# Turning the row maxima on TensorE: an fp32 transpose of 8 columns against an fp32r product with 128 columns of weights

## Chip, cores, metric

One core of a Trainium2 chip runs the whole program in one launch. The metric is the device time in microseconds, as the median of several executions.

## What is computed

Two layers of a macaron network on x of 8 x 256 tokens by 512 features: a half feed-forward block, a mixing block and a half feed-forward block in each. All the work that this change touches lies in the attention of the second layer, with 128 heads over 256 tokens in 8 batches:

```python
def _L1_attn_ref(x, Wq_down, Wq_up, Wq_rope, Wkv_down, Wk_up, Wv_up, Wk_rope, Wo):
    c_q = x @ Wq_down
    c_kv = x @ Wkv_down
    q_c = (c_q @ Wq_up).reshape(b, s, N_HEADS, HEAD_DIM)
    q_r = (x @ Wq_rope).reshape(b, s, N_HEADS, ROPE)
    k_c = (c_kv @ Wk_up).reshape(b, s, N_HEADS, HEAD_DIM)
    v_c = (c_kv @ Wv_up).reshape(b, s, N_HEADS, HEAD_DIM)
    k_r = x @ Wk_rope
    scores = (jnp.einsum('bqhd,bkhd->bhqk', q_c, k_c) + jnp.einsum('bqhd,bkd->bhqk', q_r, k_r)) / scale
    attn = jax.nn.softmax(scores, axis=-1)
    out = jnp.einsum('bhqk,bkhd->bqhd', attn, v_c)
    return out.reshape(b, s, N_HEADS * HEAD_DIM) @ Wo
...
x = x + _L1_attn_ref(_layernorm(x, axis=-1), ...)
```

The softmax subtracts a row maximum. Where the kernel takes that maximum from, and how it brings it from a column of partitions into a row, is what the change is about.

## The kernel before, in words

The program has four parts that follow each other: the first layer and the first feed-forward block of the second (from the start to about 560 us), the projections of the attention (to about 650 us), the attention itself (to about 2260 us), and the output projection with the last feed-forward block. Matrices are held as a high and a low half in fp32r, so that a product is three TensorE passes: high by high, low by high, high by low (`split_products`, L53 to L55).

The attention is a software pipeline over 256 units. A unit is a pair of heads with one group of 512 tokens (two batches of 256). In step k each engine works at several units: TensorE makes the queries of unit k, the maxima of unit k-1, the turned maxima of unit k-2, the scores of unit k-3, and in every second step the products with the values for the units k-6 and k-5. There are 33 turns of 8 steps, the last of which only drains the pipeline; the first two and the last two are written out, the rest is a loop whose waits take their values from registers. Each engine has its own program and waits for counting semaphores. The order on TensorE within a step is written out by hand in `pe_step`:

1. maxima(0) and maxima(1) of unit k-1: two products each at L1248, weights 72 rows x 128 columns (queries), 256 moving columns (keys), fp32r. They give approximate scores, of which only the row maxima are used.
2. the first half of the queries of unit k: six products at L53 to L55 with 512 columns each, weights 128x128.
3. in even steps the products with the values, called PV below: 32 products at L1283 with 256 columns, weights of 32 columns (bf16), four side by side in four groups of columns of the array.
4. the turn of unit k-2, called T below, at L1292: the 128x8 tile of maxima is the weights, the 128x128 identity moves, and the result is 8x128 in PSUM.
5. maxima(2) and maxima(3) of unit k-1, four products at L1248.
6. the second half of the queries, then eight products for the scores of unit k-3 at L1310 and L1311, with 512 columns.

Around T: VectorE reduces each of the four maxima blocks to two columns of `MXS` (`reduces`, L1359) and signals `maxed`. T waits for four such signals, and for the exponentials of an older unit, since its result (`TR`) borrows the first columns of the PSUM that the scores use. VectorE then reads `TR` at L1378, negates it, adds a constant and writes the row `NM` (8x128), SyncE copies `NM` into row 88 of the moving operand `X1` (L1143), and the scores of the next step contain the negative maximum as one more row of their contraction. ScalarE takes the exponentials and casts them to fp16 (L1335, L1339), GpSimd makes the low half (L1180).

```python
            if active(i, k, 2):
                wait_unit(pe, m["maxed"], i, k, 2, 4, 4)
                wait_unit(pe, m["exps"], i, k, 4, 2, 1)
                nc.tensor.transpose(TR, MXS[:, k % 2, :], ident[:, :]).then_inc(m["max_t"], 1)
            if active(i, k, 1):
                maxima(2)
                maxima(3)
```

In a profile a product on TensorE is two records: the load of the weights (LDWEIGHTS, engine PEld) and the product (MATMUL, engine PE), both with the line of the product.

Of the kernel before, what the change touches and what calls it, by code (L numbers as in the profile page):

```python
# [5 lines left out]
F32 = mybir.dt.float32  # L6
F32R = mybir.dt.float32r
# [3 lines left out]
ALU = mybir.AluOpType  # L11
# [3 lines left out]
P = 128  # L15
# [6 lines left out]
S = 256  # L22
# [23 lines left out]
LIFT = math.log(16.0) / SC  # L46
# [11 lines left out]
def build(nc, x, wT, mwT, maskT, a_er, b_er, coef, scal, bias, ffw, wdown, wqu, wku, wvu, wrope, wo, out):  # L58
    ctx = ExitStack()
    with ctx:  # L60
        def sem(name):
            return ctx.enter_context(nc.semaphore(name))

        def sbuf(stack, name, shape, dt):
            return stack.enter_context(nc.sbuf_tensor(name, shape, dt))
# [12 lines left out]
        def bank(n):  # L78
            return psum[:, 512 * n:512 * n + 512]


        ident = sbuf(ctx, "ident", [P, P], F32)
# [45 lines left out]
        set_b = ExitStack()  # L128
# [2 lines left out]
        X1 = sbuf(set_b, "X1", [P, G, 2, GW], F32R)  # L131
        OSB = sbuf(set_b, "OSB", [P, 2, S], F32)
        VR = sbuf(set_b, "VR", [P, 2 * GT, 2, HD], F32)
        MXS = sbuf(set_b, "MXS", [P, 2, 8], F32)
        NM = sbuf(set_b, "NM", [8, 2, P], F32R)
        sbuf(set_b, "b_gap", [P, 176], F32)
        XAH = sbuf(set_b, "XAH", [P, DC, TOK], F32R)
        XAL = sbuf(set_b, "XAL", [P, DC, TOK], F32R)
        K1 = sbuf(set_b, "K1", [P, TOK], F32R)
# [196 lines left out]
        def inverse_root(pool, s, n):  # L336

            pool.wait_ge(s["var"], n + 1)
            if n > 0:
                pool.wait_ge(s["normed"], GT * n)  # L340
            nc.gpsimd.tensor_tensor(rstd[:, :], veps[:, :], minus_half[:, :], ALU.pow).then_inc(s["rstd"], 1)  # L341
# [372 lines left out]
        def project_pool(pool):  # L714
            pool.wait_ge(sp1["w_loaded"], 16 * 7)
            nc.gpsimd.tensor_scalar(b_wdh[:, :, :], b_wd[:, :].rearrange("p (c n) -> p c n", c=DC), 1.0, 1.0, ALU.mult,
                                    ALU.mult).then_inc(sp1["wd_high"], 1)
            for n in range(3):
                nc.gpsimd.tensor_scalar(b_uph[n], b_up[n], 1.0, 1.0, ALU.mult, ALU.mult).then_inc(sp1["up_high"], 1)
            inverse_root(pool, sb, 1)  # L720
            split_rope(pool, 0, 0, 0, 0)
            pool.wait_ge(m["wr_low"], 1)
            nc.gpsimd.memset(K1[ROPE:96, :].bitcast(F32), 1.0).then_inc(m["ones"], 1)
            pool.wait_ge(m["ones"], 1)
            nc.gpsimd.memset(VST[:, :, :, :], 0.0).then_inc(m["vst_init"], 1)
            pool.wait_ge(m["vst_init"], 1)
            nc.gpsimd.memset(values(0, NT)[:, :, :, :, NV], 1.0).then_inc(m["vst_init"], 1)
            for g in range(2, G):
                inverse_root(pool, sb, g)

        def values(t0, t1):

            return VST[:, t0:t1, :, 0:OR].rearrange("p t h (d e) -> p t h d e", e=NTERM)
# [170 lines left out]
        def project_pe(pe):  # L904
# [66 lines left out]
        m = dict((n, sem("m_" + n)) for n in (  # L971
            "ones", "x_zero", "vst_init", "wraw_loaded", "wr_high", "wr_low", "q_ps", "q_high1", "q_high", "q_low",
            "mx_ps", "maxed", "max_t", "neg_max", "waited", "scores", "exps", "p_high", "p_low", "vst", "pv", "pv_out"))
# [6 lines left out]
        ST = (psum[:, 0:1024], psum[:, 1024:2048])  # L980
        MX = (bank(4), bank(5))
        QR = bank(6)
        AUX = bank(7)
        PVO, TR = AUX[:, 0:S], ST[0][0:8, 0:P]


        sc = dense_sems("c_", NORM + FFN)
# [104 lines left out]
        def steps(eng, step):  # L1092

            for i in range(2):
                for k in range(TURN):
                    step(eng, i, k)
            with eng.Fori(2, TURNS - 1) as i:
                for k in range(TURN):
                    step(eng, i, k)
            for i in (TURNS - 1, TURNS):  # L1100
                for k in range(TURN):
                    step(eng, i, k)
# [111 lines left out]
        def split_rope(pool, i, k, w, n):  # L1214
            pool.wait_ge(m["wraw_loaded"], (n + 1) * 16)
            if not isinstance(i, int) or TURN * i + k > 0:
                pool.wait_ge(m["q_ps"], count(i, k, 0, 1, 0))
            pool.sem_inc(m["waited"], 1)
            nc.gpsimd.tensor_scalar(WRH[:, w, :], WRAW[:, w, :], 1.0, 1.0, ALU.mult,
                                    ALU.mult).then_inc(m["wr_high"], 1)  # L1220
            pool.wait_ge(m["wr_high"], n + 1)
            nc.gpsimd.tensor_tensor(WRL[:, w, :], WRAW[:, w, :], WRH[:, w, :], ALU.subtract).then_inc(m["wr_low"], 1)
# [16 lines left out]
        def pe_step(pe, i, k):  # L1239
# [32 lines left out]
            if active(i, k, 5) and k % 2 == 0:  # L1272
# [4 lines left out]
                for kt in range(2):  # L1277
                    for half_p in (PH, PL):
                        for h in range(2):
                            for j in range(4):  # L1280
# [5 lines left out]
                                                        start=(kt == 0 and half_p is PH and h == 0),  # L1286
                                                        stop=(kt == 1 and half_p is PL and h == 1))
                last.then_inc(m["pv"], 1)
            if active(i, k, 2):
                wait_unit(pe, m["maxed"], i, k, 2, 4, 4)  # L1290
                wait_unit(pe, m["exps"], i, k, 4, 2, 1)
                nc.tensor.transpose(TR, MXS[:, k % 2, :], ident[:, :]).then_inc(m["max_t"], 1)  # L1292
            if active(i, k, 1):
                maxima(2)
                maxima(3)
# [57 lines left out]
        def dve_step(dve, i, k):  # L1353
            tg = k % G

            def reduces(js):
                for j in js:
                    wait_unit(dve, m["mx_ps"], i, k, 1, 4, j + 1)
                    nc.vector.tensor_reduce(MXS[:, (k - 1) % 2, 2 * j:2 * j + 2],  # L1359
                                            MX[j % 2].rearrange("p (q n) -> p q n", q=2), AXX,  # L1360
                                            ALU.max).then_inc(m["maxed"], 1)

            if active(i, k, 1):
                wait_unit(dve, m["max_t"], i, k, 3, 1, 1)
                reduces((0, 1))
            if k == 0 and from_turn(i, 2):
                for n in (1, 2):
                    invert_terms(dve, i - 1, n)
            if active(i, k, 5) and k % 2 == 0:
                a = (k - 6) % G // 2  # L1370
                dve.wait_ge(m["pv"], pairs_of(i, k - 5))
                if active(i, k, 9):
                    dve.wait_ge(sums_out[a], i * (TURN // G * 16) + ((k - 10) // G + 1) * 16)
                nc.vector.tensor_copy(OSB[:, a, :], PVO).then_inc(m["pv_out"], 1)
            if active(i, k, 2):
                wait_unit(dve, m["max_t"], i, k, 2, 1, 1)
                wait_dma(dve, row_in, i, k, 4, 16)
                nc.vector.tensor_scalar(NM[:, k % 2, :], TR, -1.0, LIFT, ALU.mult, ALU.add).then_inc(m["neg_max"], 1)  # L1378
            if active(i, k, 1):
                reduces((2, 3))  # L1380
            if k == 1 and from_turn(i, 2):
                invert_terms(dve, i - 1, 3)
            if k == 7 and from_turn(i, 1):
                invert_terms(dve, i, 0)
            if active(i, k, 0):
                wait_unit(dve, m["q_high1"], i, k, 0, 1, 1)
                nc.vector.tensor_tensor(X2[0:ROPE, tg, 0, :], QR[0:ROPE, :], X1[0:ROPE, tg, 0, :], ALU.subtract)  # L1387
                wait_unit(dve, m["q_high"], i, k, 0, 1, 1)
                nc.vector.tensor_tensor(X2[0:ROPE, tg, 1, :], QR[ROPE:P, :], X1[0:ROPE, tg, 1, :],
                                        ALU.subtract).then_inc(m["q_low"], 1)  # L1390
# [104 lines left out]
        with nc.Block() as block:  # L1495
            @block.sync
            def _(sp):
                sp.dma_start(WRAW[:, 0, :], wrope[0]).then_inc(m["wraw_loaded"], 16)
                project_sync(sp)
                sp.wait_ge(m["ones"], 1)  # L1500
                steps(sp, sync_step)
                out_sync(sp)

            @block.gpsimd
            def _(pool):
                project_pool(pool)
                pool.wait_ge(m["vst_init"], 2)
                pool.wait_ge(sp1["v_out"], NT)
                steps(pool, pool_step)
                out_pool(pool)  # L1510

            @block.vector
            def _(dve):
                project_dve(dve)
                steps(dve, dve_step)
                out_dve(dve)

            @block.scalar
            def _(act):
                project_act(act)  # L1520
                steps(act, act_step)
                out_act(act)

            @block.tensor
            def _(pe):
                project_pe(pe)

                pe.wait_ge(sp1["v_out"], NT)
                pe.wait_ge(sp1["ex_low"], NEX * G)
                pe.wait_ge(sp1["k_low"], G)  # L1530
                steps(pe, pe_step)
                out_pe(pe)

# [54 lines left out]
```

## Time and profile before

| what | us |
|---|---|
| median of 3 runs | 2704.89 |
| lowest and highest run | 2703.8, 2707.94 |
| the profiled execution | 2707.09 |
| its span, first to last instruction | 2705.0 |

The profile is of one execution. Its page gives the busy time of each engine, the span in 40 slices, the chain of work that ended last and the costliest groups of instructions. Besides the page, the trace answers for a stretch of time: the timeline lists instructions in order of time (start, duration, engine, line, operation, operands and shapes, and in brackets idle time ahead of them; equal neighbours are merged with a count, and their duration is then from the first start to the last end). Starts in it are rounded to 0.01 us. Matmuls are pipelined, so that records of neighbours overlap: what a product costs its successors is read from the distance of starts, not from its duration.

### The profile page before, as it was taken

The numbers are of one execution on the slowest core, as the hardware profiler recorded it, in microseconds if no ns is written. First come the engines' busy times: TensorE is split into PE (matmuls) and PEld (weight loads), VectorE is DVE, ScalarE is ACT, GpSimd is POOL, SyncE is SP. The second block draws the span as 40 slices with busy tenths as digits, with TensorE's granted clock in tenths as the row PEclk, the third lists the DMA queues.
The fourth block names the chain that finished last, engine by engine and source line by source line (L and its number), as shares of the span: only waits on it lengthen the run. The fifth ranks groups of instructions, "written<-read, shape, count | busy, mean of one in ns | idle before, by whom it ended". The sixth has DMA issues, their size and how long they took to land.

```text
span 2705.0 us, 54319 instructions
## 1 busy us (share of the span) xinstructions
PE 2636.8 (97%) x16052; PEld 2139.0 (79%) x16052; DVE 1576.4 (58%) x2761; ACT 1611.3 (60%) x1984; POOL 1648.6 (61%) x1452
## 2 busy tenths in 40 slices
PE   7999999987999999999999999999999999899999
PEld 5878888865788888888888888888888887788887
DVE  6772222255677777777777777777777773322222
ACT  2331222155888888888888888888888884121221
POOL 2442000010899999999999999999999996710000
PEclk9999999998999999999999999999999998899999
DMA  3112000035333333333433433333433337500000
GB/s 136 48 58 78 16 16 0 16 134 197 84 95 92 96 94 96 96 90 96 102 87 95 99 88 98 97 88 97 100 91 93 98 91 221 167 32 0 16 16 16
DMA packets 122153, 224.93 MB, mean 83 GB/s; under 512 B 23666, under 2 KB 50290, under 8 KB 121715
## 3 DMA queue, kind: packets, MB, share of 16 engines
q1 hardware_dynamic: 121570, 223.71, 30.7%
q8 instruction: 31, 0.51, 0.1%
q10 hardware_dynamic: 528, 0.52, 0.1%
q14 instruction: 24, 0.19, 0.0%
HBM read 103.55 MB, written 52.43 MB: 58 GB/s over the span
## 4 chain that ended last, share of the span: by engine, by line
PE 74%; DMA 1%; ACT 1%; DVE 1%; POOL 1%; issue 0%; ACTq 0%; SPq 0%; POOLq 0%; DVEq 0%
PE psum L53 14%; PE psum L54 13%; PE psum L55 13%; PE psum L1248 9%; PE psum L1311 9%; PE psum L1310 9%; PE psum L1283 5%; PE psum L1292 1%; POOL PL L1180 0%; DMA exq<-X 0%; PE psum L356 0%; DMA att_n<-b_xn 0%; PE psum L938 0%; DVE X L808 0%; DMA X<-x_mid 0%
## 5 line engine op out<-in xcount | busy, mean ns | idle before, releaser
L1180 POOL TENSOR_TENSOR PL<-PB,PH 128x1024 f16<-128x1024 f32 x512 | 1088.4, 2146 | 81.9 <-ACT PH L1339 81.9
L1359 DVE TENSOR_REDUCE MXS<-psum 128x2 f32<-128x512 f32 x1024 | 656.9, 682 | 32.2 <-PE psum L1248 5.5
L1339 ACT CAST PH<-PB 128x1024 f16<-128x1024 f32 x512 | 535.9, 1047 | 44.0
L1335 ACT ACTIVATE PB<-psum 128x1024 f32<-128x1024 f32 x512 | 523.4, 1022 | 14.9 <-PE psum L1311 7.3
L53 PE MATMUL psum<-XAH,WRH 128*128 128x512 f32 x1024 | 411.8, 402 | 1.0 <-ACT VA L899 0.7
L1311 PE MATMUL psum<-X,K 128*128 128x512 f32 x1024 | 409.3, 400 | 0.0
L1310 PE MATMUL psum<-X,K 89*128 89x512 f32 x1024 | 407.6, 398 | 0.6 <-DVE NM L1378 0.6
L54 PE MATMUL psum<-XAH,WRL 128*128 128x512 f32 x1024 | 404.3, 395 | 0.0
L55 PE MATMUL psum<-XAL,WRH 128*128 128x512 f32 x1024 | 402.2, 393 | 0.0
L491 ACT ACTIVATE SG<-psum 128x512 f32<-128x512 f32 x88 | 52.6, 598 | 513.6 <-PE psum L55 513.6
L341 POOL TENSOR_TENSOR rstd<-veps,minus_half 128x4 f32<-128x4 f32 x24 | 26.0, 1082 | 542.9 <-DVE veps L328 523.5
L1248 PE MATMUL psum<-K,X 72*128 72x256 f32 x2048 | 349.0, 293 | 6.7 <-ACT X L1349 3.8
L511 DVE TENSOR_TENSOR HF<-psum,SG 128x512 f32<-128x512 f32 x88 | 60.9, 692 | 479.0 <-ACT SG L491 479.0
L1248 PEld LDWEIGHTS psum<-K,X 72*128 72x128 f32 x2048 | 295.8, 190 | 50.1 <-ACT X L1349 5.9
L1387 DVE TENSOR_TENSOR X<-psum,X 64x512 fp32r<-64x512 f32 x256 | 174.7, 682 | 200.1 <-ACT X L1348 200.1
L1348 ACT CAST X<-psum 64x512 fp32r<-64x512 f32 x256 | 148.5, 580 | 231.3 <-PE psum L55 231.3
L53 PE MATMUL psum<-XTH,WH 128*128 128x512 f32 x704 | 274.9, 390 | 3.2 <-DVE XTL L378 3.2
L54 PE MATMUL psum<-XTH,WL 128*128 128x512 f32 x704 | 274.4, 390 | 0.0
L55 PE MATMUL psum<-XTL,WH 128*128 128x512 f32 x704 | 274.4, 390 | 0.0
L1310 PEld LDWEIGHTS psum<-X,K 89*128 89x128 f32 x1024 | 196.2, 192 | 46.1 <-issue 1.6
L1311 PEld LDWEIGHTS psum<-X,K 128*128 128x128 f32 x1024 | 195.8, 191 | 45.5
L55 PEld LDWEIGHTS psum<-XAL,WRH 128*128 128x128 f32 x1024 | 193.1, 189 | 44.6
(147 smaller groups left out, 4151.3 us busy)
## 6 DMA issues: line engine op xcount, KB each, us to landing
X<-X SPq DMA_DIRECT2D x256, 256.0 KB, 3.3
RAW<-in_ffw SPq DMA_DIRECT2D x44, 384.0 KB, 3.1
WRAW<-in_wrope SPq DMA_DIRECT2D x64, 256.0 KB, 3.4
att<-OSB SPq DMA_DIRECT2D x128, 128.0 KB
b_xn<-att SPq DMA_DIRECT2D x32, 512.0 KB, 5.0
exq<-X SPq DMA_DIRECT2D x16, 512.0 KB, 4.3
exk<-X SPq DMA_DIRECT2D x16, 512.0 KB, 3.7
K<-exk SPq DMA_DIRECT2D x256, 32.0 KB
```

Of the source, the lines that this page charges most:

```text
L53: nc.tensor.matmul(out, hi_w, hi_x, start=first, stop=False)
L54: nc.tensor.matmul(out, lo_w, hi_x, start=False, stop=False)
L55: return nc.tensor.matmul(out, hi_w, lo_x, start=False, stop=last)
L1180: nc.gpsimd.tensor_tensor(PL[:, k % G, half_at], PB[:, b, :], PH[:, k % G, half_at], ALU.subtract).then_inc(m["p_low"], 1)
L1248: last = nc.tensor.matmul(MX[j % 2][:, S * q:S * (q + 1)], X1[0:HI_ROWS, t1, h, S * b + P * q:S * b + P * (q + 1)], K1[0:HI_ROWS, GW * t1 ...
L1310: nc.tensor.matmul(both, K1[0:KROW + 1, ks], X1[0:KROW + 1, t3, :, qs], start=True, stop=False)
L1311: last = nc.tensor.matmul(both, K2[:, ks], X2[:, t3, :, qs], start=False, stop=True)
L1335: nc.scalar.activation(PB[:, b, :], ST[b], ACT.Exp, scale=SC).then_inc(m["exps"], 1)
L1339: nc.scalar.copy(PH[:, slot, 1024 * b:1024 * (b + 1)], PB[:, b, :]).then_inc(m["p_high"], 1)
L1348: nc.scalar.copy(X1[0:ROPE, tg, 0, :], QR[0:ROPE, :]).then_inc(m["q_high1"], 1)
L1359: nc.vector.tensor_reduce(MXS[:, (k - 1) % 2, 2 * j:2 * j + 2], MX[j % 2].rearrange("p (q n) -> p q n", q=2), AXX, ALU.max).then_inc(m["ma ...
L1387: nc.vector.tensor_tensor(X2[0:ROPE, tg, 0, :], QR[0:ROPE, :], X1[0:ROPE, tg, 0, :], ALU.subtract)
```

## The change

T becomes an ordinary product in fp32r. A new tile `MXI` of 168 columns holds, side by side, the 8 maxima of even units (columns 0 to 7), a copy of the identity in fp32r (`IDR`, columns 8 to 135), the 8 maxima of odd units (136 to 143) and 24 columns of zeros. For an even unit the weights are columns 0 to 127, for an odd unit columns 40 to 167: 128 columns in each case, of which 8 are the maxima. The moving operand is `IDR`, 128 columns. The result fills 128 partitions of the same 128 PSUM columns; the rows that matter are 0 to 7 for even units and 96 to 103 for odd ones, and VectorE reads those. GpSimd makes `IDR` and the zeros once during the projections, ahead of the ones of `K1`. The number and order of instructions on the engines in the pipeline stay.

```diff
-        MXS = sbuf(set_b, "MXS", [P, 2, 8], F32)
+        MXI = sbuf(set_b, "MXI", [P, P + 40], F32R)
+        IDR, MXS = MXI[:, 8:P + 8], (MXI[:, 0:8], MXI[:, P + 8:P + 16])
         NM = sbuf(set_b, "NM", [8, 2, P], F32R)
-        sbuf(set_b, "b_gap", [P, 176], F32)
+        sbuf(set_b, "b_gap", [P, 24], F32)
...
             pool.wait_ge(m["wr_low"], 1)
+            nc.gpsimd.tensor_scalar(IDR, ident[:, :], 1.0, 1.0, ALU.mult, ALU.mult).then_inc(m["ones"], 1)
+            pool.wait_ge(m["ones"], 1)
+            nc.gpsimd.memset(MXI[:, P + 16:P + 40].bitcast(F32), 0.0).then_inc(m["ones"], 1)
+            pool.wait_ge(m["ones"], 2)
             nc.gpsimd.memset(K1[ROPE:96, :].bitcast(F32), 1.0).then_inc(m["ones"], 1)
-            pool.wait_ge(m["ones"], 1)
+            pool.wait_ge(m["ones"], 3)
...
-        PVO, TR = AUX[:, 0:S], ST[0][0:8, 0:P]
+        PVO, TR = AUX[:, 0:S], ST[0][:, 0:P]
...
-                nc.tensor.transpose(TR, MXS[:, k % 2, :], ident[:, :]).then_inc(m["max_t"], 1)
+                nc.tensor.matmul(TR, MXI[:, 40 * (k % 2):40 * (k % 2) + P], IDR, start=True,
+                                 stop=True).then_inc(m["max_t"], 1)
...
-                    nc.vector.tensor_reduce(MXS[:, (k - 1) % 2, 2 * j:2 * j + 2],
+                    nc.vector.tensor_reduce(MXS[(k - 1) % 2][:, 2 * j:2 * j + 2],
...
-                nc.vector.tensor_scalar(NM[:, k % 2, :], TR, -1.0, LIFT, ALU.mult, ALU.add).then_inc(m["neg_max"], 1)
+                nc.vector.tensor_scalar(NM[:, k % 2, :], TR[96 * (k % 2):96 * (k % 2) + 8, :], -1.0, LIFT, ALU.mult, ALU.add).then_inc(m["neg_max"], 1)
...
-                sp.wait_ge(m["ones"], 1)
+                sp.wait_ge(m["ones"], 3)
...
                 pe.wait_ge(sp1["k_low"], G)
+                pe.wait_ge(m["ones"], 2)
                 steps(pe, pe_step)
```

## Rows read from the trace of the kernel before

**Rows 1.** The page: TensorE's busy time; its granted clock in 40 slices.

```profile
PE 2636.8 (97%) x16052; PEld 2139.0 (79%) x16052; DVE 1576.4 (58%) x2761; ACT 1611.3 (60%) x1984; POOL 1648.6 (61%) x1452
...
PEclk9999999998999999999999999999999998899999
```

**Rows 2.** Busy time by stretch (start:end, length, engines, clock, DMA): inside the attention.

```profile
1200.00:1800.00 600.00, 600.00 (x4310) 487.88 (x4310) 434.93 (x765) 497.91 (x575) 549.36 (x490) 1.00 0.38 94
```

**Rows 3.** Waits of 1200 to 1800 us (total, times, longest): longest, and TensorE's own.

```profile
ACT X L1348 <- PE psum L55: 80.8, 96, 1.4
...
PEld psum L1292 <- issue: 10.1, 48, 0.2
```

**Rows 4.** All instructions of line 1292 (T): ns min/median/max; idle before; who waited.

```profile
L1292 PEld LDWEIGHTS psum<-ident,MXS x256: 83/84/125, 658.9 to 2262.3; 128*8 128x8 f32 x128
L1292 PE MATMUL psum<-ident,MXS x256: 269/272/415, 659.1 to 2262.6; 128*8 128x128 f32 x128
...
  issue: 27.0, 127
...
  DVE NM L1378: 62.5, 130
```

**Rows 5.** Timeline around one T of an odd step, products and loads.

```profile
1306.97 0.39 PE L55 MATMUL psum<-XAL,WRH 128*128 128x512 f32 x1
1307.20 0.27 PE L1292 MATMUL psum<-ident,MXS 128*8 128x128 f32 x1
1307.23 0.36 PE L1248 MATMUL psum<-K,X 72*128 72x256 f32 x1
...
1306.97 0.09 PEld L1292 LDWEIGHTS psum<-ident,MXS 128*8 128x8 f32 x1
1307.20 0.30 PEld L1248 LDWEIGHTS psum<-K,X 72*128 72x128 f32 x2
```

**Rows 6.** Timeline of an even step: into PV, then T behind PV.

```profile
1300.16 0.40 PE L55 MATMUL psum<-XAL,WRH 128*128 128x512 f32 x1
1300.49 0.29 PE L1283 MATMUL psum<-PH,VST 128*32 128x256 f16 x4
...
1301.15 0.39 PE L1283 MATMUL psum<-PL,VST 128*32 128x256 f16 x8
1301.47 0.27 PE L1292 MATMUL psum<-ident,MXS 128*8 128x128 f32 x1
...
1301.47 0.08 PEld L1292 LDWEIGHTS psum<-ident,MXS 128*8 128x8 f32 x1 [0.21 <-issue]
1301.48 0.30 PEld L1248 LDWEIGHTS psum<-K,X 72*128 72x128 f32 x2
```

**Rows 7.** Timeline of the last PV, with an fp32r product of 128 weight columns behind.

```profile
2279.23 0.39 PE L1283 MATMUL psum<-PL,VST 128*32 128x256 f16 x8
...
2279.55 0.19 PEld L53 LDWEIGHTS psum<-XAL,XAH 128*128 128x128 f32 x1 [0.21 <-issue]
2279.66 0.19 PEld L54 LDWEIGHTS psum<-XAL,XAH 128*128 128x128 f32 x1
```

**Rows 8.** Line 53's products, ns min/median/max: 2279 to 2280 us; 1200 to 1800 us.

```profile
L53 PE MATMUL psum<-XAL,XAH x1: 504/504/504, 2279.5 to 2279.5; 128*128 128x512 f32 x1
...
L53 PE MATMUL psum<-XAH,WRH x382: 389/396/463, 1201.7 to 1797.9; 128*128 128x512 f32 x191
```

**Rows 9.** Timeline: loads behind four fp32 transposes (L356) with 128 columns of weights.

```profile
2326.13 0.19 PEld L53 LDWEIGHTS psum<-XAL,OT 128*128 128x128 f32 x1
2326.24 0.19 PEld L54 LDWEIGHTS psum<-XAL,OT 128*128 128x128 f32 x1
```

**Rows 10.** GpSimd's timeline during the projections.

```profile
571.06 0.61 POOL L1219 TENSOR_SCALAR WRH<-WRAW 128x512 fp32r<-128x512 f32 x1
...
583.53 1.03 POOL L341 TENSOR_TENSOR rstd<-veps,minus_half 128x4 f32<-128x4 f32 x1 [6.76 <-ACT b_xn L348]
```

**Rows 11.** Line 288, the plain fp32 products of the set-up, 8 in the program.

```profile
L288 PE MATMUL psum<-s_b,s_a x16: 592/592/1222, 8.2 to 16.5; 128*128 128x512 f32 x16
```

## Prediction

> **What bounds the kernel now.** I read the page first: TensorE is busy for 2636.8 of 2705.0 us, and its clock stands at the upper of its two levels, 2.4 GHz, nearly everywhere [rows 1]. The table by stretches says the same of the attention alone: in 1200 to 1800 us TensorE is busy for 600.00 of 600.00 us, GpSimd, the next, for 549.36 [rows 2]. The view of waits in that stretch holds no wait of TensorE for another engine; the others wait for TensorE (ScalarE 80.8 us for the query products). What T's load has ahead of it is "issue", 10.1 us in 48 times [rows 3]. So each nanosecond that TensorE's stream gains or loses in a step is gained or lost at the end, 256 times if it lies in every step, 126 times if it lies in the even steps in which both PV and T run (steps 6 to 256).
>
> Busy time doesn't price a product here, since records overlap. I price by the distance of starts: a load starts when the product ahead of it starts for good, so the distance from one load to the next is what one product takes of the stream.
>
> **T now.** T's load of 8 columns takes 84 ns, its product 272 ns; 127 of the 256 loads come late, 0.21 us each (27.0 us) [rows 4]. There are two cases.
>
> Odd steps: T's load starts at 1306.97, together with the last query product, and is hidden under it. T's product starts at 1307.20, 0.23 behind that product, as any would. The load of the first maxima starts at 1307.20, and with two such loads lasting 0.30 together and one 0.19, the second starts at 1307.20 + 0.30 - 0.19 = 1307.31. So T holds the stream for 0.11 us [rows 5]. The maxima product between them is recorded at 1307.23 already, but it lasts 0.36 us there.
>
> Even steps: PV's last product starts at 1301.15 + 0.39 - 0.27 = 1301.27 (the row's eight products last 0.39 together, one of them as long as T's). T's load comes at 1301.47, 0.20 later, and T's product with it at once. The load of the maxima follows 0.01 later, the second one at 1301.48 + 0.30 - 0.19 = 1301.59 [rows 6]. So an 8-column load that nothing covers costs next to nothing: T takes 0.12 us from its load on.
>
> **The change, part by part.**
>
> 1. T's load behind PV, 128 columns for 8. The late start stays: what makes it late is PV ahead of it, and the waits of T are the same. Of the row that I need there is one in the trace, the last PV of the kernel, behind which stands an fp32r product with 128 columns of weights. Its load is 0.21 late, like T's. But the next load starts 0.11 later (2279.55 to 2279.66) [rows 7], where it is 0.01 behind T's; and its product is recorded as 504 ns, where the line's median is 396 ns, 108 ns less [rows 8]. So the full load lies open, 108 ns, and the maxima load cannot start until it is through. T's small load lies open too, for 2 to 4 ns (its product is at most 274 ns there, at least 270 in the odd steps). The price is 108 - 4 = 104 ns in each of 126 steps: 126 x 0.104 = 13.1 us. By the starts alone, 0.10 to 0.11 us, it is 12.6 to 13.9 us.
>
> 2. T's own stream. 128 columns in one pass: by 0.23 us for 512 columns (L55 to T), an estimate of 0.06 us [rows 5], against 0.11 for T now. That could give back 0.05 us x 256 = 12.8 us, were T's stream what holds the next product. It isn't: the first maxima product has 128 columns of weights, their load can only start when T's product has, and an open load of that kind takes 0.11 us [rows 7]. The same shows behind the full fp32 transposes, L356, which have 128 columns of weights already: from the load of the product behind them to the next load it is 0.11 too [rows 9]. So T's slot stays at 0.11, by its successor's load; I take 0, with -0.003 us (the one place where T now shows 0.12) to 0 as bounds.
>
> 3. T's load in odd steps. 128 columns, 0.19 us by the record of any such load, under a query product of 0.23 us that now covers the 0.09 us of 8 columns [rows 5]. Nothing. If that cover were gone, it would be item 1 again.
>
> 4. VectorE's read. L1378 reads 8 rows as before, in odd units from row 96 on. VectorE waits for T already (62.5 us at 130 places) [rows 4], and the row is needed a step, some 4 us, later. In even steps it comes about 0.1 us later. Nothing.
>
> 5. GpSimd's two instructions ahead of the ones of `K1`, once. A 128x512 one of that kind takes 0.61 us, and a quarter of the width cannot take more; two of them and their waits are below 1.5 us. GpSimd then has 6.76 us of idle time before its next work that others wait for [rows 10]. SyncE and TensorE meet the new counts some 60 us later. Nothing.
>
> Sum: 13.1 us on the profiled execution's own 2707.09 us makes 2720.2 us; that execution lies 2.2 us above the median of the runs shown, 2704.89, so for the median it is **2718.0 us**, 0.48% slower. A measurement of this kernel can tell about 0.2%, 5.4 us, from no change.
>
> **The rivals.**
>
> A. The load of T is pulled ahead and hidden behind PV as it is behind the query product. Then item 1 is zero and the time stays, 2705 us. For it: in odd steps T's load does start with the product ahead of it [rows 5]. Against it: behind PV neither T's load nor that of L53 did, all are 0.21 late [rows 6, 7]. The Trainium skill, "TensorE: Matmul & The Clock Gate", on what happens when a matmul is issued, says that TensorE fetches the next weights while earlier products still run; by that rule the sum would be 2705 us, and the trace agrees in odd steps and not behind PV. Chance 0.10, with 0.04 more for half of the price (a part of the open load covered, 2711 us).
>
> B. Faster: T of 8 columns runs now in the arrangement of PV, four groups of 32 columns, and pays for the switch into and out of it; with 128 columns it doesn't. What a switch costs shows between a query product and PV: 1300.16 to 1300.49, 0.33 instead of 0.23, 0.10 us [rows 6]. This decides if more than 0.05 us of T's 0.11 is such a switch and the 128-column load behind PV is covered as in A: then 256 x 0.05 = 12.8 us go, 2692 us. Against it: the way into T in odd steps is 0.23, with no switch to be seen [rows 5], and the way out is the 0.11 of the 128-column transposes [rows 9]. The Trainium skill, "TensorEngine Tiling (Array Packing)", under its key properties, says that changing the tiling mode drains TensorE; the trace agrees around PV, and shows none around T in the odd steps. Chance 0.05.
>
> C. Slower by more: an fp32r product of 128 moving columns is not one pass. The trace has fp32r at 256 and 512 columns alone. Plain fp32 has two records for each product, 592 ns each with 512 columns [rows 11]; at that rate T would stream for four passes, 0.24 instead of 0.11 us, 256 x 0.13 = 33 us on top of 13: 2751 us. Against it: an fp32r product has one record (L53 382 of them for 96 units with four each) of 396 ns with 512 columns [rows 8], and nothing in the program treats 128 columns otherwise. Chance 0.05.
>
> **How the numbers follow.** Forecast 0.76, A 0.10 and its half 0.04, B 0.05, C 0.05. The forecast's own range is the price of item 1 from 0.09 to 0.115 us, 11.3 to 14.5 us, less at most 0.8 us of item 2 (0.003 x 256), with the scatter of a median: 2715 to 2721.5 us. To leave out no more than 2 in 10 it reaches down to A: **2704 to 2721.5 us**. Faster by over 0.2%: B, 0.05. Within 0.2%: A and half of the half price, 0.12. Slower: 0.83.
>
> **What would show it.** The stretch from the first T to the last, 658.9 to 2262.3 us [rows 4], is 13 us longer, and nothing else is. T's load is 0.19 us long, as late behind PV as now, and the next load 0.11 behind it instead of 0.01; T's product is recorded as some 0.33 us behind PV and 0.22 to 0.23 us elsewhere. In odd steps the second maxima load stays 0.11 behind the first. TensorE still waits for no other engine. I am wrong if the load behind PV shows no 0.1 us (A), if the slot in odd steps falls towards 0.06 (B), or if it grows past 0.2 (C).

## The result, and the profile after

The changed kernel takes 2712.89 us (median of 8 runs, 2708.41 to 2717.58), the kernel before 2704.35 us (8 runs, 2702.0 to 2707.94). The ratio is 1.003, with a 95% interval of 1.0021 to 1.0038: slower by 8.5 us, where 13.1 was forecast. The direction and the place are as forecast, the size is two thirds of it.

The page of the kernel after, TensorE's busy time and its clock in 40 slices, against [rows 1]:

```profile
PE 2641.9 (97%) x16052; PEld 2161.3 (80%) x16052; DVE 1584.8 (58%) x2761; ACT 1611.5 (59%) x1984; POOL 1650.7 (61%) x1454
...
PEclk9999999998999999999999999999999999999999
```

As many products as before, 22 us more of loads; in the attention the clock is the same, the full 2.4 GHz (1.00 in the next line). The stretch of 1200 to 1800 us (start:end, length, then PE, PEld, DVE, ACT, POOL) and the waits in it (total, times, longest), against [rows 2, 3]:

```profile
1200.00:1800.00 600.00, 600.00 (x4288) 494.03 (x4288) 434.63 (x760) 494.07 (x570) 546.82 (x488) 1.00 0.37 94
```

```profile
ACT X L1354 <- PE psum L55: 84.8, 95, 1.6
...
PEld psum L1297 <- issue: 10.1, 48, 0.2
```

TensorE is still the bound and in this stretch still waits for nobody; fewer of its products fit into 600 us (4288 for 4310). T is now at L1297. All its instructions (ns min/median/max), against [rows 4]:

```profile
L1297 PEld LDWEIGHTS psum<-MXI x256: 186/187/334, 656.9 to 2269.6; 128*128 128x128 f32 x128
L1297 PE MATMUL psum<-MXI x256: 221/298/329, 657.1 to 2269.7; 128*128 128x128 f32 x128
...
  issue: 27.3, 127
...
  DVE NM L1384: 54.9, 130
```

The load grew from 84 to 187 ns and is late as often as before (127 times, 27.3 us). The product has two lengths: 221 ns where the load is covered, some 0.33 us where it is not. The first T to the last now takes 2269.6 - 656.9 = 1612.7 us, 9.3 us more than in [rows 4], where 13 was forecast. An even step of the kernel after, T behind PV, products and loads, against [rows 6]:

```profile
1303.54 0.39 PE L1288 MATMUL psum<-PL,VST 128*32 128x256 f16 x8
1303.86 0.33 PE L1297 MATMUL psum<-MXI 128*128 128x128 f32 x1
...
1303.86 0.19 PEld L1297 LDWEIGHTS psum<-MXI 128*128 128x128 f32 x1 [0.21 <-issue]
1303.96 0.30 PEld L1253 LDWEIGHTS psum<-K,X 72*128 72x128 f32 x2
```

T's load is 0.21 us late as before, but the load of the maxima follows it by 0.10 to 0.11 (0.01 before). That is the open load. An odd step, against [rows 5]:

```profile
1296.74 0.40 PE L55 MATMUL psum<-XAL,WRH 128*128 128x512 f32 x1
1296.97 0.22 PE L1297 MATMUL psum<-MXI 128*128 128x128 f32 x1
1297.03 0.34 PE L1253 MATMUL psum<-K,X 72*128 72x256 f32 x1
...
1296.74 0.19 PEld L1297 LDWEIGHTS psum<-MXI 128*128 128x128 f32 x1
1296.97 0.30 PEld L1253 LDWEIGHTS psum<-K,X 72*128 72x128 f32 x2
```

Here the larger load is hidden under L55, and the second maxima load still starts 0.30 - 0.19 = 0.11 behind the first. T's stream did become shorter: the maxima product is recorded 0.06 behind T instead of 0.03 and lasts 0.34 us, which reads as T's stream ending at 0.06 and the product then standing until its own weights are there.

### The profile page after: what moved, and what is told of

Same layout as the page of the kernel before. It is cut to its first block, busy times and chain, and to the rows that moved or that the text cites. A ratio compares the mean times of both kernels' runs of the same rounds, so it can differ in the third digit from the quotient of the medians.

```text
span 2709.7 us, 54321 instructions
## 1 busy us (share of the span) xinstructions
PE 2641.9 (97%) x16052; PEld 2161.3 (80%) x16052; DVE 1584.8 (58%) x2761; ACT 1611.5 (59%) x1984; POOL 1650.7 (61%) x1454
## 4 chain that ended last, share of the span: by engine, by line
PE 74%; DMA 2%; ACT 1%; DVE 1%; POOL 1%; issue 0%; SPq 0%; ACTq 0%; POOLq 0%; DVEq 0%
PE psum L53 14%; PE psum L55 13%; PE psum L54 13%; PE psum L1253 9%; PE psum L1317 9%; PE psum L1316 9%; PE psum L1288 5%; PE psum L1297 1%; POOL PL L1185 0%; DMA exq<-X 0%; PE psum L357 0%; DMA att_n<-b_xn 0%; PE psum L943 0%; DMA X<-X 0%; DVE X L813 0%
## 5 line engine op out<-in xcount | busy, mean ns | idle before, releaser
L1365 DVE TENSOR_REDUCE MXI<-psum 128x2 fp32r<-128x512 f32 x1024 | 658.1, 684 | 35.3 <-PE psum L1253 6.0
L55 PE MATMUL psum<-XAL,WRH 128*128 128x512 f32 x1024 | 402.9, 394 | 0.0
L1253 PE MATMUL psum<-K,X 72*128 72x256 f32 x2048 | 340.7, 288 | 6.4 <-ACT X L1355 3.8
L55 PE MATMUL psum<-XTL,WH 128*128 128x512 f32 x704 | 273.9, 389 | 0.0
L55 PEld LDWEIGHTS psum<-XAL,WRH 128*128 128x128 f32 x1024 | 193.0, 189 | 43.6
```

What stands on the lines that cost most here:

```text
L55: return nc.tensor.matmul(out, hi_w, lo_x, start=False, stop=last)
L1253: last = nc.tensor.matmul(MX[j % 2][:, S * q:S * (q + 1)], X1[0:HI_ROWS, t1, h, S * b + P * q:S * b + P * (q + 1)], K1[0:HI_ROWS, GW * t1 ...
L1365: nc.vector.tensor_reduce(MXS[(k - 1) % 2][:, 2 * j:2 * j + 2], MX[j % 2].rearrange("p (q n) -> p q n", q=2), AXX, ALU.max).then_inc(m["ma ...
```

## The experiments

Eleven kernels were run, in three sets, each beside the kernel before on the same chip. For each the table has what its trace shows in the loop (720 to 2200 us): the mean distance from T's load behind PV to the next load, from that to the one after, and the length of two steps (first load of PV to the first load of the next PV), over 117 or 118 pairs of steps. Columns are those of T's weights. In e2 and e3 one pair of steps holds a wait of TensorE that no other pair of any kernel has; the mean without it stands in brackets. Where a kernel puts the maxima into other rows of the result, VectorE reads them there (rows 0 to 7 in e2, e3, e5 and e10, from row 32 on in odd units in e9); the diffs below leave that line out.

| kernel | T behind PV | T in odd steps | T's load to next, ns | next to second, ns | two steps, us | median us | ratio, 95% interval |
|---|---|---|---|---|---|---|---|
| before | 8, transpose | 8, transpose | 4.1 | 111.3 | 12.549 | 2704.35 | |
| e4_before_again | 8, transpose | 8, transpose | 4.1 | 111.1 | 12.549 | 2705.51 | 1.0001, 0.9992 to 1.001 |
| e3_all8 | 8, transpose | 8, transpose | 4.3 | 111.1 | 12.565 (12.555) | 2704.99 | 0.9997, 0.9988 to 1.0006 |
| e1_even8 | 8, transpose | 128, fp32r | 4.2 | 111.0 | 12.535 | 2703.24 | 0.9992, 0.9983 to 1.0001 |
| e5_fp32r8 | 8, fp32r | 8, fp32r | 8.3 | 110.8 | 12.557 | 2706.71 | 1.0001, 0.9992 to 1.001 |
| e10_cols32 | 32, fp32r | 32, fp32r | 28.3 | 111.7 | 12.570 | 2709.67 (one run) | |
| e9_cols64 | 64, fp32r | 64, fp32r | 55.0 | 111.6 | 12.602 | 2710.78 | 1.0012, 1.0002 to 1.0021 |
| e6_tr128 | 128, transpose | 128, transpose | 4.2 | 165.2 | 12.608 | 2711.77 | 1.0018, 1.0009 to 1.0027 |
| after | 128, fp32r | 128, fp32r | 108.4 | 111.6 | 12.636 | 2712.89 | 1.003, 1.0021 to 1.0038 |
| e8_after_again | 128, fp32r | 128, fp32r | 108.4 | 111.6 | 12.639 | 2716.68 | 1.0034, 1.0021 to 1.0048 |
| e2_odd8 | 128, fp32r | 8, transpose | 108.4 | 111.6 | 12.658 (12.652) | 2716.03 | 1.004, 1.0026 to 1.0053 |
| e11_row0 | 128, fp32r | 128, fp32r | 108.3 | 111.7 | 12.640 | 2711.51 (one run) | |
| e7_t_first | ahead of PV: 128, fp32r | 128, fp32r | | | 12.603 | 2708.52 | 1.0006, 0.9997 to 1.0015 |

Ratios count against the runs of the kernel before in the same set (medians 2705.32, 2707.02 and 2706.71 us).

**e1_even8: the change in odd steps alone.**

```diff
+                if k % 2 == 0:
+                    nc.tensor.transpose(TR[0:8, :], MXS[k % 2].bitcast(F32), ident[:, :])
+                else:
                     nc.tensor.matmul(TR, MXI[:, 40 * (k % 2):40 * (k % 2) + P], IDR, ...)
```

> The turn T behind PV (even steps) is again the fp32 transpose with 8 columns of weights; T in odd steps keeps the fp32r product with 128 columns. Theory 'open load' (the whole cost is the 128-column load that lies open behind PV): behind PV the load of the maxima follows T's load by 0.004 us again instead of 0.108, two steps take 12.55 us instead of 12.64, and the time is that of the kernel before, 2704 us, ratio 1.000 +- 0.001. Rival 'every T costs' (128 columns or 128 result rows cost something in each of the 256 steps): half of the measured 8.5 us stays, 2708.5 us, ratio 1.0016.

Measured 0.9992 (0.9983 to 1.0001): no cost is left. The loads behind PV, in this kernel:

```profile
1300.37 0.08 PEld L1298 LDWEIGHTS psum<-ident,MXI 128*8 128x8 f32 x1 [0.21 <-issue]
1300.37 0.19 PEld L1253 LDWEIGHTS psum<-K,X 72*128 72x128 f32 x1
```

Both start at 1300.37; nothing lies open. That every T costs a share is out. Two steps are 14 ns shorter than before, which was not expected.

**e2_odd8: the change in even steps alone.**

```diff
+                if k % 2 == 1:
+                    nc.tensor.transpose(TR[0:8, :], MXS[k % 2].bitcast(F32), ident[:, :])
+                else:
                     nc.tensor.matmul(TR, MXI[:, 40 * (k % 2):40 * (k % 2) + P], IDR, ...)
```

> The reverse of e1_even8: T in odd steps is the 8-column transpose, T behind PV the fp32r product with 128 columns. Open load: the same as the change, T's load to the next load 0.108 us behind PV, two steps 12.64 us, 2713 us, ratio 1.003. Every T costs: half, 2708.5 us, ratio 1.0016.

Measured 1.004 (1.0026 to 1.0053), 10.7 us by the medians: all of the cost. The mean of two steps, 12.658 us, holds one pair of 13.452 us (all others take at most 12.70), in which TensorE waits for a transfer:

```profile
795.94 0.39 PE L1320 MATMUL psum<-X,K 128*128 128x512 f32 x1
796.61 0.73 PE L1253 MATMUL psum<-K,X 72*128 72x256 f32 x4 [0.29 <-DMA X<-exq]
```

Without that pair two steps take 12.652 us, 103 ns more than before. That is the open load, 104 ns, nearly in full, and 13 to 16 ns more than with the whole change. So the change's odd half gives a little back.

**e3_all8: all but T's instruction.**

```diff
-                nc.tensor.matmul(TR, MXI[:, 40 * (k % 2):40 * (k % 2) + P], IDR, ...)
+                nc.tensor.transpose(TR[0:8, :], MXS[k % 2].bitcast(F32), ident[:, :])
```

> All of the change but T's instruction: the tile MXI, GpSimd's two instructions, the fp32r maxima and the waits stay, T is the 8-column transpose in every step. Open load: 2704 us, ratio 1.000, two steps 12.55 us. If the layout or the preparation had a cost or a gain of its own (as the 4.6 us between the forecast 13.1 and the measured 8.5 us would suggest, a gain), the ratio is 0.9983, 2699.7 us.

0.9997 (0.9988 to 1.0006): the tile, GpSimd's two instructions and the waits cost and give nothing that the time shows. Its loop too holds one long pair, of 13.646 us, with waits of TensorE for the same transfer and for VectorE; without it two steps take 12.555 us, 6 ns more than in the kernel before, so that a few ns of difference between two kernels say nothing. The missing 4.6 us are not there.

**e4_before_again and e8_after_again: the two kernels, unchanged.**

> The kernel before, unchanged, as one of the compared kernels: ratio 1.000, with an interval of about +-0.001, and two steps of 12.55 us. If two steps, or the stretches ahead of and behind the attention, differ from the first profile by some us, that is what a single profile can't tell.

> The changed kernel, unchanged: ratio 1.003, two steps 12.64 us, 2713 us; it shows how much the stretches around the attention differ from profile to profile.

Two steps repeat within 0.003 us (12.549 twice, 12.636 and 12.639), but the spans of the profiles do not: 2705.0 and 2699.1 us for the kernel before, 2709.7 and 2714.8 for the one after. What varies from execution to execution by some us lies outside the loop: over all thirteen profiles the stretch ahead of the first T takes 655.2 to 660.5 us, that from the last T on 440.1 to 444.0 us. The loop is therefore read from the profiles, the whole from the ratios.

**e5_fp32r8: one pass, 8 columns.**

```diff
-                nc.tensor.matmul(TR, MXI[:, 40 * (k % 2):40 * (k % 2) + P], IDR, ...)
+                nc.tensor.matmul(TR[0:8, :], MXS[k % 2], IDR, start=True, stop=True)
```

> T is a one-pass fp32r product in every step, but with the 8 columns of maxima alone as weights. Open load: the columns of the load set the price, so behind PV nothing lies open, and in odd steps T's slot stays at 0.11 us by the load of the maxima: 2704 us, ratio 1.000. Rival 'arrangement': an ordinary product with 8 columns runs in the arrangement of columns that PV has, and a switch costs some 0.10 us: in each odd step one on the way in and one on the way out (0.1 to 0.2 us x 130 = 13 to 26 us), in even steps it moves from the way into T to the way out: 2717 to 2730 us, ratio 1.005 to 1.010, and behind PV T's load is 0.11 us behind PV's last product instead of 0.20.

1.0001 (0.9992 to 1.001): the columns are the price, not the number format. All of T in this kernel, and an odd step:

```profile
L1297 PEld LDWEIGHTS psum<-MXI x256: 85/86/130, 659.1 to 2262.0; 128*8 128x8 f32 x128
L1297 PE MATMUL psum<-MXI x256: 221/222/308, 659.3 to 2262.0; 128*8 128x128 f32 x128
```

```profile
1295.02 0.39 PE L55 MATMUL psum<-XAL,WRH 128*128 128x512 f32 x1
1295.25 0.22 PE L1297 MATMUL psum<-MXI 128*8 128x128 f32 x1
1295.31 0.33 PE L1253 MATMUL psum<-K,X 72*128 72x256 f32 x1
```

T's product is recorded 50 ns shorter than the transpose (222 for 272 ns), and the time stays: rival B's one-pass gain is not to be had as long as the maxima load comes next. Nor is there a switch of arrangement: T stands 0.23 behind L55, as any product, though it has 8 columns.

**e6_tr128: a transpose with 128 columns.**

```diff
-                nc.tensor.matmul(TR, MXI[:, 40 * (k % 2):40 * (k % 2) + P], IDR, ...)
+                nc.tensor.transpose(TR, MXI[:, 40 * (k % 2):40 * (k % 2) + P].bitcast(F32), ident[:, :])
```

> T is the fp32 transpose again, but with the 128 columns of the new tile as weights. A load of 128 columns for an fp32 transpose is recorded as 140 ns, one for an fp32r product as 190 ns. Open load: some 50 ns less lies open behind PV, 0.054 us instead of 0.104: 126 x 0.054 = 6.8 us by the sum, and by the ratio of measured to forecast (8.5 of 13.1) some 4.4 us: 2708 to 2711 us, ratio 1.0016 to 1.0025. If fp32r and not the columns were the cost, 2704 us.

1.0018 (1.0009 to 1.0027), as expected by the ratio. Its loads behind PV:

```profile
1304.28 0.14 PEld L1297 LDWEIGHTS psum<-ident,MXI 128*128 128x128 f32 x1 [0.21 <-issue]
1304.29 0.36 PEld L1253 LDWEIGHTS psum<-K,X 72*128 72x128 f32 x2
```

The next load is listed at once here, and the open time shows in the second, 0.36 - 0.19 = 0.17 behind the first instead of 0.11. The sum to the second load, 169.4 ns, is 54.0 more than before (115.4): half the fp32r price, as the shorter load has it (138 ns recorded for 187).

**e7_t_first: the changed T ahead of PV.** The six lines of T are moved, unchanged, in front of PV's block.

```diff
+            if active(i, k, 2):
+                ...
+                nc.tensor.matmul(TR, MXI[:, 40 * (k % 2):40 * (k % 2) + P], IDR, ...)
             if active(i, k, 5) and k % 2 == 0:
...
-            if active(i, k, 2):
-                ...
```

> The changed kernel with T ahead of PV in even steps, so that T's load of 128 columns lies under the query product ahead of it; what lies open behind PV is then the load of the maxima, 0.108 us. Open load: T ahead of PV adds its own stream, some 0.06 us, and two steps are 0.05 us longer than before and 0.05 us shorter than with the change, 12.60 us: 126 x 0.05 = 6.5 us less than the change by the sum, 2707 to 2711 us, ratio 1.001 to 1.0025. If the load were not what costs, the time of the change, 2713 us.

Two steps are 12.603 us, as expected. The ratio, 1.0006 (0.9997 to 1.0015), lies below the expected 1.001 to 1.0025: the kernel is faster than the change (1.003) and not to be told from before. Products and loads around T and PV:

```profile
1302.43 0.40 PE L55 MATMUL psum<-XAL,WRH 128*128 128x512 f32 x1
1302.67 0.22 PE L1280 MATMUL psum<-MXI 128*128 128x128 f32 x1
1302.82 0.40 PE L1293 MATMUL psum<-PH,VST 128*32 128x256 f16 x8
...
1302.43 0.19 PEld L1280 LDWEIGHTS psum<-MXI 128*128 128x128 f32 x1
1302.82 0.10 PEld L1293 LDWEIGHTS psum<-PH,VST 128*32 128x32 bf16 x2 [0.20 <-issue]
```

T's load is covered by L55, and PV starts 0.15 behind T: 0.06 of stream and the 0.09 to 0.10 that PV's start costs anyhow [rows 6]. So where no 128-column load follows, T's stream is what it takes, by this estimate 0.06 us.

**e9_cols64 and e10_cols32: fewer columns.**

```diff
-                nc.tensor.matmul(TR, MXI[:, 40 * (k % 2):40 * (k % 2) + P], IDR, ...)
+                nc.tensor.matmul(TR[0:64, :], MXI[:, 104 * (k % 2):104 * (k % 2) + 64], IDR, ...)
```

The other one takes 32 columns from `136 * (k % 2)` on.

> T is the fp32r product with 64 columns of weights (8 of them the maxima) in every step. Open load, in proportion to the columns: behind PV the next load follows T's load by 8.3 ns with 8 columns (e5_fp32r8) and by 108.4 ns with 128, so by 55 ns with 64, and two steps are some 0.05 us longer than before, 126 x 0.047 = 5.9 us at most, 2709 to 2712 us. If the price came with full 128-column weights alone (an arrangement, not a length), 8 ns and 2705 us, or the full 108 ns.

> T with 32 columns of weights, fp32r, in every step. Open load in proportion: the next load 28 ns behind T's load behind PV; 126 x 0.020 = 2.5 us over the 8 columns, which one look at the time can't tell, but the distance of the loads can. If by length only above some width: 8 ns.

The loads behind PV with 64 columns:

```profile
1303.44 0.13 PEld L1297 LDWEIGHTS psum<-MXI 128*64 128x64 f32 x1 [0.21 <-issue]
1303.50 0.19 PEld L1253 LDWEIGHTS psum<-K,X 72*128 72x128 f32 x1
```

With 32 columns:

```profile
1302.28 0.11 PEld L1297 LDWEIGHTS psum<-MXI 128*32 128x32 f32 x1 [0.21 <-issue]
1302.31 0.30 PEld L1253 LDWEIGHTS psum<-K,X 72*128 72x128 f32 x2
```

0.06 and 0.03 us; as means 8.3, 28.3, 55.0 and 108.4 ns with 8, 32, 64 and 128 columns. That is a straight line of (108.4 - 8.3) / 120 = 0.834 ns for a column. The Trainium skill, "TensorE: Matmul & The Clock Gate", under LDWEIGHTS, gives a load's time in ns as the columns of weights divided by 1.2, 0.833 ns a column; the trace agrees for fp32r weights, and for the fp32 transpose of e6, with 54 ns open for 128 columns, it does not.

**e11_row0: VectorE reads row 0 in every unit.** The odd units' maxima are left out of the scores.

```diff
-   nc.vector.tensor_scalar(NM[:, k % 2, :], TR[96 * (k % 2):96 * (k % 2) + 8, :], ...)
+   nc.vector.tensor_scalar(NM[:, k % 2, :], TR[0:8, :], ...)
```

> The changed kernel, but VectorE reads rows 0 to 7 of the result in odd units too, where the maxima are in rows 96 to 103: the odd units' scores get another constant in place of the maximum, so that the output is not the reference's; the amount of work is unchanged. In the kernels with the 128-column fp32r product in odd steps the six query products behind T take some 10 ns less together than in the others. If that comes from VectorE's read at row 96 (292 ns instead of 279, and the next reduction 33 ns later), those six are back at 1.275 us here and two steps take 12.65 to 12.66 us. If it comes from the product itself, they stay at 1.263 us and two steps at 12.637 us.

Two steps 12.640 us, the six query products behind T in odd steps 1.265 us: the place of the read is not the cause of the small gain in odd steps.

## Why the prediction was right, and where it was off

**The range**: the measured median, 2712.89 us, lies below the forecast's own range, 2715 to 2721.5 us. It lies inside the stated one, 2704 to 2721.5 us, only because that was drawn down to rival A, which did not come true; as to the size, that is luck.

**What bounds the kernel**: as forecast. In the loop TensorE waits for nobody in the profile after, and what is added to its stream comes out in the length of two steps.

**Item 1, the open load**: the place, the cause and the price held. 108.4 - 4.1 = 104.3 ns in each of 126 even steps is 13.1 us, the forecast term. e1 takes it away, e2 alone brings it, e5 shows it to be the columns, e9 and e10 that it goes with their number, e7 that under cover T costs its stream instead (two steps 54 ns longer than before, not 87 to 90).

**Item 2, T's stream, and the odd steps**: T's own slot did what was said: in odd steps the second maxima load follows the first by 108.4 ns (108.2 before), since the successor's load sets it. The step that was off is that items 2 and 3 put the odd steps at nothing. There the six query products behind T take 1.265 and 1.260 us in the two profiles of the changed kernel, against 1.282 and 1.276 in the two of the kernel before (first query load behind T to the first score load, means over the loop). In even steps they shrink as well, from 1.281 and 1.279 to 1.269 and 1.274 us, and other groups grow by some ns. Together the loop grew by 87 to 90 ns for two steps, not 104: 10.9 to 11.3 us instead of 13.1. e1 and e2 show that what is missing belongs to T's form in odd steps: without the load's price the loop is 14 ns shorter than before (e1), and with the old T in odd steps it is 13 to 16 ns longer than with the change (e2). Why is open. It isn't the one pass (e5: 1.281), nor fewer than 128 columns of it (e10: 1.282; e9: 1.283), nor 128 columns by themselves (e6: 1.280), nor VectorE's read (e11); only fp32r with 128 columns has it, with 1.260 to 1.268 us in the five kernels that have this T in odd steps and 1.274 to 1.283 us in the eight others.

**Items 3 to 5**: the covered load in odd steps shows at 1296.74 under L55; VectorE waits less for T (54.9 us for 62.5), and in 1200 to 1800 us no other engine waits for VectorE; the preparation has no price (e3). Item 4 looked at the row alone. Nearer is the PSUM: the scores of the same step overwrite T's result and wait until VectorE has read it. In an even step of the kernel after, 1.25 us lie between the end of that read (1304.41 + 0.27) and the first score product (1305.93), so it costs nothing here:

```profile
1304.41 0.27 DVE L1384 TENSOR_SCALAR NM<-psum 8x128 fp32r<-8x128 f32 x1
...
1305.93 0.40 PE L1316 MATMUL psum<-X,K 89*128 89x512 f32 x1
```

**The rest of the difference**: the loop gives 10.9 to 11.3 us, the ratios 8.5 (5.7 to 10.3) and 9.2 us (5.7 to 13.0). What is left is 2 to 3 us, in a program whose single executions, unchanged, lie between 2700.8 and 2710.9 us. It is hardly chance alone, since the other kernels with a longer loop show it too: by loop and ratio e6 is 7.4 and 4.9 us slower than before (at most 7.3 by the interval), e9 6.7 and 3.2 (at most 5.7), e7 6.8 and 1.6 (at most 4.1). From the first T to the last the change adds 9.3 us in one pair of profiles and 10.8 in the other (1612.9 in e8, 1602.1 in e4), and e7's 1608.9 us are 5.5 to 6.8 more than before. So in e7 at least what is missing lies ahead of the first T or behind the last, where single profiles differ by 4 to 5 us; the cause stays open.

**The rivals**: A (the load hidden behind PV) fell with the 0.10 us in every even step. B fell in e5: one pass with 8 columns gains nothing, and there is no switch into T to save. C fell with 221 ns for T's product where its load is covered.

No version beats both kernels beyond doubt: e1_even8, the old T behind PV and the new one in odd steps, is faster than the change (0.9992 with an interval up to 1.0001, against 1.0021 and more), and its loop is 14 ns for two steps, 1.8 us in all, shorter than before, which its interval does not tell from nothing.

## What to carry to other kernels

A small product on a busy TensorE took the longer of two things here: its own stream, and the load of the weights of the product behind it. Where nothing covers the load of its own weights, that load comes on top: behind PV 108.4 ns, and then 111.6 to the second maxima load. Halving the stream is worth nothing while a 128-column load follows (e5), and widening fp32r weights costs 0.83 ns a column where the product stands behind PV. Look up the distance of the loads in each place where the product stands, not the mean over all of them, and look through a mean over a loop for single long turns, as in e2.

## What was not expected of the hardware

- The open load grows evenly with the columns of fp32r weights, from 8.3 ns with 8 to 108.4 ns with 128, with no step at 32 or 64. An fp32 transpose pays half of that for 128 columns, 54 ns.
- A product of 8, 32 or 64 columns of weights between products of 128 shows no change of arrangement: T's load to the next load takes 227, 229 and 234 ns in odd steps as means, the length of the product ahead. Only PV, with four groups of columns side by side, pays on both sides: its first product stands 0.33 us behind the query product instead of 0.23 [rows 6], and the load behind it is 0.21 us late. The Trainium skill, "TensorEngine Tiling (Array Packing)", under its key properties, tells of a drain where the tiling mode changes; the traces agree at both ends of PV alone.
- Products of one kind with 512 columns don't stand at one distance: in the loop's query and score products the means by position run from 227 to 240 ns where the next load is not late, and a change elsewhere moves them by a few ns each. Forty such products lie in two steps, so 15 ns in the sum of two steps come and go with the form of one small product.
